# Running maximum's small operations ahead of the last low part on GpSimd, in two attention layers

## The chip, the cores and the metric

The kernel runs on one core of a Trainium2 chip as one program. The metric is device microseconds of one execution: median 3432.34 us of three runs (3430.48 to 3435.28). A core has TensorE (matrix products into PSUM), VectorE, ScalarE, GpSimd (called POOL in the profile; it cannot read PSUM) and SyncE, which issues DMAs here. Each has a queue of its own that it works through in order; they wait for each other by semaphores.

## The reference

A model of four layers over 128 rows of 256 numbers: each layer adds a cross attention over a context of 12544 rows, a self attention and a feed-forward part. The change touches the cross attention of layers 0 and 1, which have the same shape:

```python
Q = split_heads(norm(x) @ Wq + bq)          # 128 rows, 16 heads of 16
K = split_heads(ctx @ Wk + bk)              # 12544 keys
V = split_heads(ctx @ Wv + bv)
attn = softmax(Q @ K.T / 4, axis=-1)        # 16 x 128 x 12544
x = x + (attn @ V) @ Wo + bo
```

All of it is float32. The kernel reaches that precision by splitting operands into an upper part and the low part that is left (`hi`, `lo`), and adding the products of the parts.

## The kernel before

`narrow_attention` does this once for layer 0 (tiles named `l0x_...`) and once for layer 1 (`l1x_...`). The keys come in 14 chunks of 896, and a chunk in 7 tiles of 128. Each engine has a function `slots(i, st, ...)` with seven slots t = 0 to 6. The slots of step st do two things interleaved: the probabilities and sums of chunk st, and the preparation of chunk st+1 (its keys, values and maxima). There is a step -1 that only prepares, a loop of six trips with two steps each (`Fori`), and two last steps.

In slot t TensorE does: two of the four key products in slots 0 and 1 (key), value(t) of the next chunk (line 591), some of the 32 products from which maxima are taken (top, line 631), between them the scores of tile t+1 in two halves (lines 654 and 658), then sums(t), the products of probabilities and values (line 684). In slot 6 it does value(6), shift (line 641), a key of the chunk after the next, scores of tile 0 of the next chunk, sums(6), and another key. Keys, values, tops and shift share a ring of three PSUM banks: each waits until the piece three places earlier has been read out (`ring_free`).

VectorE takes the low parts of keys (klo, line 476) and values (vrest, line 486), the maxima (line 497; the last one is followed by line 501, which joins them with the running maximum and signals `top_ready`), the low part of one half of the probabilities (plo, line 515), and in layer 0 an absolute maximum of the context (line 529). How many maxima fall into each slot is the tuple `TOPS`.

ScalarE takes the upper parts: of the context (chi, line 374), keys (khi, line 381) and values (line 388), the factor keep = exp(fall), and for both halves of a tile exp into p (line 404) and again into phi (line 405).

GpSimd splits values further (value_parts, lines 297 and 300; v(t) below), takes the context's low part (lower, clo, line 289) in slots 2 and 4, the low part of the other half of the probabilities (plo(t), line 307), and scales the sums (line 337). In slot 6 it does step_max: with the new running maximum it forms fall = old - new (line 316), negated (line 317) and, by lines 321, 324, 327 and 330, three bfloat16 columns of the negated maximum. TensorE's shift turns these columns into rows; VectorE copies them from PSUM (line 508), and the scores of the next chunk start from them. GpSimd's order around this place is: slot 5: value_parts(5), plo(6); slot 6: value_parts(6), step_max, plo(0) of the next chunk.

Ahead of the steps VectorE splits the weights (line 150 casts, line 151 subtracts), while GpSimd takes the low part of the first chunk; then VectorE forms the split queries (`q_ready`), and TensorE waits for all weights and for the queries before step -1.

Of the kernel before, what the change touches and what calls it, by code (L numbers as in the profile page):

```python
# [13 lines left out]
F32 = mybir.dt.float32  # L14
# [11 lines left out]
DT = D // P  # L26
# [121 lines left out]
def split(nc, out_hi, out_lo, src, chain):  # L148

    chain(nc.vector.tensor_copy(out_hi, src))  # L150
    return nc.vector.tensor_tensor(out_lo, src, out_hi.bitcast(F32), ALU.subtract)


def narrow_attention(core, name, wq, wk, wv, wo, bq, bk, bv, bo, scale):
# [13 lines left out]
    nc = core.nc  # L168
    heads, dh = 16, 16
    per = heads // DT  # L170
    LOOPS = NCH // 2
    VW = 3 * dh + 1
    AW = 2 * dh + 1
    UW = per * P
    ACC, RING0, RINGS = 4, 5, 3
    FIRST = name == "l0x"
    TOPS = (5, 6, 6, 6, 5, 4, 0)
    PMAX = 2 * heads
    LAST = TPC - 1

# [32 lines left out]
    with Scope(core, name) as s:  # L213
# [26 lines left out]
        columns = lambda k: mcols[:].rearrange("p (u j) (r n) -> p u r j n", u=2, r=2)[:, :, :, :, k]  # L240
        ps = core.psum
        ident = core.ident()
        (ones_ready, weights_split, q_in_psum, q_ready, hi_ready, lo_ready, ctx_seen, k_in_psum, khi_ready,
         v_in_psum, v1_ready, rest_ready, v2_ready, v_ready, top_in_psum, ring_free, top_ready, max_step, columns_ready,
         shift_in_psum, fall_ready, keep_ready, acc_scaled, acc_free, st_full, phi_ready, plo_ready, plo_pool,
         pv_done, o_ready, oT_in_psum, oT_ready, y_in_psum, chain_sem, pool_chain, ctx_in) = s.signals(
            "ones_ready weights_split q_in_psum q_ready hi_ready lo_ready ctx_seen k_in_psum khi_ready "
            "v_in_psum v1_ready rest_ready v2_ready v_ready top_in_psum ring_free top_ready max_step columns_ready "
            "shift_in_psum fall_ready keep_ready acc_scaled acc_free st_full phi_ready plo_ready plo_pool "
            "pv_done o_ready oT_in_psum oT_ready y_in_psum chain_sem pool_chain ctx_in")  # L250
# [3 lines left out]

        def count(i, per_step, extra):

            return i * (2 * per_step) + extra

        def tile(st, t):

# [14 lines left out]
        def _(pool):  # L275
# [5 lines left out]
            pool.sem_inc(acc_free, 1)  # L281
            chain(nc.gpsimd.memset(mcols[:], 0.0))
            chain(nc.gpsimd.memset(acc[:], 0.0))
            chain(nc.gpsimd.memset(maxima[:], -3.0e38))

            def lower(i, c, k):

                pool.wait_ge(hi_ready, i * (4 * DT) + (2 * (DT * c + k) + 2))
# [21 lines left out]
            def step_max(i, st):  # L310

                b = st % 2
                at = count(i, 4, 4 * st)
                old, new = maxima[:, b, :, 2], maxima[:, 1 - b, :, 2]
                pool.wait_ge(top_ready, count(i, 1, st + 1))
                nc.gpsimd.tensor_tensor(fall[:, b], old, new, ALU.subtract).then_inc(fall_ready, 1)
                nc.gpsimd.tensor_tensor(negated[:], core.shift_row(heads), new, ALU.subtract).then_inc(max_step, 1)
                if st > 0:
                    pool.wait_ge(shift_in_psum, count(i, 2, 2 * st))
                pool.wait_ge(max_step, at + 1)  # L320
                nc.gpsimd.tensor_tensor(columns(0), by_rows(negated[:]), by_rows(zeros[:, 0:heads]),
                                        ALU.add).then_inc(max_step, 1)
                pool.wait_ge(max_step, at + 2)
                nc.gpsimd.tensor_tensor(by_rows(rest[:]), by_rows(negated[:]), columns(0),
                                        ALU.subtract).then_inc(max_step, 1)
                pool.wait_ge(max_step, at + 3)
                nc.gpsimd.tensor_tensor(columns(1), by_rows(rest[:]), by_rows(zeros[:, 0:heads]),
                                        ALU.add).then_inc(max_step, 1)
                pool.wait_ge(max_step, at + 4)
                nc.gpsimd.tensor_tensor(columns(2), by_rows(rest[:]), columns(1),  # L330
                                        ALU.subtract).then_inc(columns_ready, 1)

            def acc_scale(i, st):

# [5 lines left out]
            def slots(i, st, more, loads):  # L340

                for t in range(TPC):
                    if more:
                        value_parts(i, st + 1, t)
                    if loads and t in (2, 4):
                        lower(i, st + 2, t // 2 - 1)
                    if t == LAST and more:
                        step_max(i, st + 1)
                        prob_rest(i, st + 1, 0)
                    elif st >= 0 and t < LAST:  # L350
                        prob_rest(i, st, t + 1)
                    if t == 1 and st >= 0:
                        acc_scale(i, st)

            for k in range(DT):
                lower(0, 0, k)
            slots(0, -1, True, True)
            with pool.Fori(0, LOOPS - 1) as i:
                for st in range(2):
                    slots(i, st, True, True)  # L360
            for st in range(2):
                slots(LOOPS - 1, st, st == 0, False)

        @block.scalar
        def _(act):
            norm.scalar(act)

            def upper(i, c, n):

                k, cols = n // 2, slice((n % 2) * BLK, (n % 2 + 1) * BLK)  # L370
                act.wait_ge(ctx_in, i * 32 + 16 * (c + 1))
# [35 lines left out]
            def slots(i, st, more, more2, loads):  # L407

                for t in range(TPC):
# [13 lines left out]
                    if t == LAST and more2:  # L423
                        key(i, st + 2, 1)

            for n in range(2 * DT):
                upper(0, 0, n)
            key(0, 0, 0)
            key(0, 0, 1)
            slots(0, -1, True, True, True)  # L430
            with act.Fori(0, LOOPS - 1) as i:
                for st in range(2):
                    slots(i, st, True, True, True)
            for st in range(2):
                slots(LOOPS - 1, st, st == 0, False, False)

        @block.vector
        def _(dve):
            chain = Chain(dve, chain_sem)
            chain(nc.vector.memset(onesb[:], 1.0))  # L440
            nc.vector.tensor_copy(identb[:], ident).then_inc(ones_ready, 1)
            chain(nc.vector.memset(v[:, :, :, :, dh:dh + 1].rearrange("p a t h w -> p (a t h) w"), 1.0))
            norm.vector(dve, chain)

            for n, (hi, lo, w) in enumerate(((wkh, wkl, wk), (wvh, wvl, wv))):
                for k in range(DT):
                    last = split(nc, hi[:, k], lo[:, k], w(0, k), chain)
                    if k + 1 < DT:
                        chain(last)
                    elif n == 0:  # L450
                        last.then_inc(weights_split, 1)
                        dve.wait_ge(weights_split, 1)
            last.then_inc(weights_split, 1)
# [71 lines left out]

            def seen(i, c, k):

                dve.wait_ge(ctx_in, i * 32 + 16 * (c + 1))
                return nc.vector.tensor_reduce(ctx_tops[:, bass.ds(i * (2 * DT) + (DT * c + k), 1)], ctxb[:, k], AX.X,
                                               ALU.max, apply_absolute_value=True)  # L530

            def slots(i, st, more, more2, loads):
# [27 lines left out]
            key_rest(0, 0, 0)  # L560
            key_rest(0, 0, 1)
            slots(0, -1, True, True, True)
            with dve.Fori(0, LOOPS - 1) as i:
                for st in range(2):
                    slots(i, st, True, True, True)
            for st in range(2):
                slots(LOOPS - 1, st, st == 0, False, False)

            if FIRST:
                dve.wait_ge(ctx_seen, NCH * DT)  # L570
# [14 lines left out]
        def _(pe):  # L585
# [102 lines left out]
            def slots(i, st, more, more2):  # L688

                for t in range(TPC):  # L690
# [2 lines left out]
                    groups3 = halves(t) if more else ((), (), ())  # L693
                    if t < 2 and more:
                        key(i, st + 1, t + 2)
                    if more:
                        value(i, st + 1, t)
                    if t == LAST and more:
                        shift(i, st + 1)
                    if t == LAST and more2:  # L700
# [15 lines left out]
                last = products(ps[:, 4, hf * P:(hf + 1) * P],  # L716
                                [(wq(0, k, hf), norm.xnT[:, k, :]) for k in range(DT)])
            last.then_inc(q_in_psum, 1)
            pe.wait_ge(weights_split, 1)
            key(0, 0, 0)  # L720
            key(0, 0, 1)
            pe.wait_ge(ones_ready, 1)
            pe.wait_ge(weights_split, 2)
            pe.wait_ge(q_ready, 1)
            slots(0, -1, True, True)
            with pe.Fori(0, LOOPS - 1) as i:
                for st in range(2):
                    slots(i, st, True, True)
            for st in range(2):
                slots(LOOPS - 1, st, st == 0, False)  # L730

            pe.wait_ge(o_ready, 1)
            for k in range(DT):
# [2279 lines left out]
```

## Time and profile before

| what | value |
|---|---|
| median of three runs | 3432.34 us |
| profiled execution | 3433.92 us |
| its span, first to last instruction | 3432.1 us |
| TensorE busy over the span | 2799.4 us, 82% |
| VectorE | 2230.0 us, 65% |
| ScalarE | 1920.7 us, 56% |
| GpSimd | 1204.9 us, 35% |

The shares are means over stages with different limits. The two cross attentions that the change touches lie at about 9.7 to 794 us and 889.7 to 1667 us of the span. Times in rows are microseconds from the start of the span; the granted clock (PEclk) is that of TensorE, as a share of full speed.

### The profile page before, as it was taken

How to read it: one execution, taken by the hardware profiler on the slowest of the kernel's cores; microseconds unless marked ns; L12 is line 12 of the kernel's file. 1: busy time of each engine (PE TensorE's matmuls, PEld its weight loads, DVE VectorE, ACT ScalarE, POOL GpSimd, SP SyncE). 2: the span in 40 equal slices, each digit the busy share in tenths (PEclk: the TensorE clock that was granted, in tenths of full speed). 3: DMA queues.
4: the chain of work that ended last, by engine and by line, in shares of the span. 5: the costliest groups of instructions: out<-in, count | busy, mean ns of one | idle time of the engine just before them, and what ended most of it. 6: DMA issues, size and time to landing. Idle time of an engine off the chain costs nothing. (4 is left out here: it accounts for less than half of the span.)

```text
span 3432.1 us, 84090 instructions
## 1 busy us (share of the span) xinstructions
PE 2799.4 (82%) x32394; PEld 2166.1 (63%) x32394; DVE 2230.0 (65%) x3882; ACT 1920.7 (56%) x2960; POOL 1204.9 (35%) x1353
## 2 busy tenths in 40 slices
PE   6887878885788888888567774499999999999995
PEld 4666666663466666666423563287878787878874
DVE  6766767664566767767332585577777777777773
ACT  2665656662165666656400381176767676767772
POOL 3756657561256656656201230311111111111110
PEclk8998999996599999989689885599999999999997
DMA  2000000001000000000188451100000000000002
GB/s 105 23 12 23 12 23 23 12 2 46 32 13 23 12 23 23 12 23 2 52 326 331 133 171 68 32 13 13 13 14 13 13 13 13 13 13 13 2 2 80
DMA packets 33148, 153.39 MB, mean 45 GB/s; under 512 B 3328, under 2 KB 3584, under 8 KB 27392
## 3 DMA queue, kind: packets, MB, share of 16 engines
q1 hardware_dynamic: 30720, 141.63, 11.5%
q0 software_dynamic: 2048, 6.29, 0.6%
q8 instruction: 288, 4.72, 0.6%
q14 instruction: 92, 0.75, 0.1%
HBM read 147.78 MB, written 0.13 MB: 43 GB/s over the span
## 5 line engine op out<-in xcount | busy, mean ns | idle before, releaser
L1124 DVE TENSOR_TENSOR l3x_plo<-l3x_p,l3x_phi 128x512 f16<-128x512 f32 x392 | 290.6, 741 | 119.6 <-ACT l3x_phi L985 114.5
L307 POOL TENSOR_TENSOR l0x_plo<-l0x_p,l0x_phi 128x1024 f16<-128x1024 f32 x98 | 225.6, 2302 | 244.5 <-ACT l0x_phi L405 244.4
L307 POOL TENSOR_TENSOR l1x_plo<-l1x_p,l1x_phi 128x1024 f16<-128x1024 f32 x98 | 221.7, 2262 | 239.2 <-ACT l1x_phi L405 239.1
L984 ACT ACTIVATE l3x_p<-psum,l3x_unscale 128x512 f32<-128x512 f32 x392 | 269.3, 687 | 42.6 <-PE psum L1279 37.6
L877 POOL TENSOR_TENSOR l3x_negated<-l3x_shift,l3x_maxima 128x4 f32<-128x4 f32 x56 | 33.0, 590 | 716.7 <-DVE l3x_maxima L1110 716.7
L985 ACT ACTIVATE l3x_phi<-psum,l3x_unscale 128x512 f16<-128x512 f32 x392 | 267.3, 682 | 0.0
L404 ACT ACTIVATE l0x_p<-psum 128x1024 f32<-128x1024 f32 x196 | 201.2, 1027 | 112.2 <-PE psum L658 80.4
L404 ACT ACTIVATE l1x_p<-psum 128x1024 f32<-128x1024 f32 x196 | 201.2, 1027 | 107.4 <-PE psum L658 76.0
L497 DVE TENSOR_REDUCE l0x_maxima<-psum 128x1 f32<-128x448 f32 x448 | 248.0, 617 | 19.6 <-DVE l0x_vrest L486 13.5
L497 DVE TENSOR_REDUCE l1x_maxima<-psum 128x1 f32<-128x448 f32 x448 | 247.8, 617 | 18.6 <-DVE l1x_vrest L486 13.1
L1106 DVE TENSOR_REDUCE l3x_maxima<-psum 128x1 f32<-128x448 f32 x448 | 256.6, 614 | 0.3 <-PE psum L1253 0.2
L1206 PE MATMUL psum<-l3x_wvh,l3x_chi 128*128 128x256 f32 x784 | 246.6, 315 | 3.3 <-DVE l3x_maxima L1106 2.7
L959 ACT ACTIVATE l3x_khi<-psum 128x448 f16<-128x448 f32 x224 | 121.9, 544 | 192.7 <-PE psum L1206 192.6
L1091 DVE TENSOR_TENSOR l3x_klo<-psum,l3x_khi 128x448 f16<-128x448 f32 x224 | 139.8, 625 | 138.1 <-ACT l3x_khi L959 137.0
L1206 PE MATMUL psum<-l3x_wvl,l3x_chi 128*128 128x256 f32 x784 | 222.9, 284 | 0.0
L1206 PE MATMUL psum<-l3x_wvh,l3x_clo 128*128 128x256 f32 x784 | 222.8, 284 | 0.0
L966 ACT ACTIVATE l3x_v<-psum 128x256 f16<-128x256 f32 x392 | 152.7, 389 | 122.1 <-PE psum L1206 115.9
L1292 PEld LDWEIGHTS psum<-l3x_v,l3x_phi 128*128 128x128 f16 x1568 | 141.4, 96 | 109.6 <-issue 54.5
L1292 PE MATMUL psum<-l3x_v,l3x_phi 128*128 128x65 f16 x1568 | 188.1, 195 | 25.1 <-DVE l3x_plo L1124 20.8
L405 ACT ACTIVATE l0x_phi<-psum 128x1024 f16<-128x1024 f32 x196 | 200.4, 1023 | 0.0
L405 ACT ACTIVATE l1x_phi<-psum 128x1024 f16<-128x1024 f32 x196 | 200.4, 1023 | 0.0
L631 PE MATMUL psum<-l1x_khi,l1x_qh 64*128 64x448 f32 x448 | 162.3, 447 | 36.9 <-DVE l1x_maxima L497 19.5
(826 smaller groups left out, 9849.4 us busy)
## 6 DMA issues: line engine op xcount, KB each, us to landing
l1f_up<-w_up SPq DMA_DIRECT2D x32, 1024.0 KB, 11.5
l1f_down<-w_down SPq DMA_DIRECT2D x32, 512.0 KB, 10.5
l0x_ctx<-ctxT SPq DMA_DIRECT2D x14, 896.0 KB, 4.7
l1x_ctx<-ctxT SPq DMA_DIRECT2D x14, 896.0 KB, 4.7
l2x_ctx<-ctxT SPq DMA_DIRECT2D x28, 448.0 KB, 4.1
l2x_ctx<-ctx SPq DMA_DIRECT2D x28, 448.0 KB, 3.5
l3x_ctx<-ctxT SPq DMA_DIRECT2D x14, 896.0 KB, 4.7
l3f_w<-mlps SPq DMA_DIRECT2D x3, 2180.0 KB, 8.4
```

The costliest lines, as they stand in the source:

```text
L307: nc.gpsimd.tensor_tensor(plo[:, at % 2, UW:2 * UW], p32[:, 1], phi[:, at % 2, UW:2 * UW], ALU.subtract).then_inc(plo_pool, 1)
L404: nc.scalar.activation(p32[:, u], src, ACT.Exp)
L405: nc.scalar.activation(phi[:, at % 2, u * UW:(u + 1) * UW], src, ACT.Exp).then_inc(phi_ready, 1)
L497: nc.vector.tensor_reduce(maxima[:, st % 2, h, blk:blk + 1], ps[:, RING0 + at % RINGS, 0:BLK], AX.X, ALU.max).then_inc(ring_free, 1)
L631: nc.tensor.matmul(out[:, 0:BLK], qh[rows, h // per, m * P:(m + 1) * P], khi[rows, st % 2, h // per, blk * BLK:(blk + 1) * BLK], start=Tru ...
L966: nc.scalar.activation(v[:, st % 2, t, :, 0:dh], ps[:, RING0 + at % RINGS, 0:D].rearrange("p (h w) -> p h w", h=heads), ACT.Copy).then_inc ...
L984: nc.scalar.activation(shape(p32[:, at % 2]), src, ACT.Exp, scale=unscale[:, g:g + 1])
L985: nc.scalar.activation(shape(phi[:, at % 2]), src, ACT.Exp, scale=unscale[:, g:g + 1]).then_inc(phi_ready, 1)
L1106: nc.vector.tensor_reduce(maxima[:, st // groups % 2, st % groups, n // 2, n % 2:n % 2 + 1], ps[:, RING0 + at % RINGS, 0:BLK], AX.X, ALU.m ...
L1124: nc.vector.tensor_tensor(plo[:, at % 2], p32[:, at % 2], phi[:, at % 2], ALU.subtract).then_inc(plo_ready, 1)
L1206: last = nc.tensor.matmul(out, lhsT, rhs, start=(n == 0), stop=(n == len(pairs) - 1))
L1292: nc.tensor.matmul(out, phi[:, at % 2, cols], v[:, b, t, h, 0:AW], start=(t == 0 and h == 0), stop=True, skip_group_check=True)
```

## The change

On GpSimd step_max moves from slot 6 (behind value_parts(6)) to slot 5 (behind value_parts(5), ahead of plo(6)). Within it, fall moves from first to last. The 32 maxima of a step are spread over slots 6,6,6,6,6,2,0 instead of 5,6,6,6,5,4,0. In the preparation the weights' upper parts are cast by ScalarE, the first chunk's low part and the first fill of `maxima` move from GpSimd to VectorE, and TensorE waits for key weights, value weights and queries one after the other, each ahead of its first use. `BODY = 2` and `LOOPS = (NCH - 2) // BODY` give the loops the same two steps and six trips as before; `count` says the same with other names.

```diff
-    LOOPS = NCH // 2
+    BODY = 2
+    LOOPS = (NCH - 2) // BODY
...
-    TOPS = (5, 6, 6, 6, 5, 4, 0)
+    TOPS = (6, 6, 6, 6, 6, 2, 0)
...
             chain(nc.gpsimd.memset(acc[:], 0.0))
-            chain(nc.gpsimd.memset(maxima[:], -3.0e38))
...
                 pool.wait_ge(top_ready, count(i, 1, st + 1))
-                nc.gpsimd.tensor_tensor(fall[:, b], old, new, ALU.subtract).then_inc(fall_ready, 1)
                 nc.gpsimd.tensor_tensor(negated[:], core.shift_row(heads), new, ALU.subtract).then_inc(max_step, 1)
...
                 nc.gpsimd.tensor_tensor(columns(2), by_rows(rest[:]), columns(1),
                                         ALU.subtract).then_inc(columns_ready, 1)
+                nc.gpsimd.tensor_tensor(fall[:, b], old, new, ALU.subtract).then_inc(fall_ready, 1)
...
+                    if t == LAST - 1 and more:
+                        step_max(i, st + 1)
                     if t == LAST and more:
-                        step_max(i, st + 1)
                         prob_rest(i, st + 1, 0)
                     elif st >= 0 and t < LAST:
                         prob_rest(i, st, t + 1)
...
-            for k in range(DT):
-                lower(0, 0, k)
             slots(0, -1, True, True)
...
+            for hi, w in ((wkh, wk), (wvh, wv)):
+                for k in range(DT):
+                    nc.scalar.activation(hi[:, k], w(0, k), ACT.Copy).then_inc(weights_upper, 1)
             for n in range(2 * DT):
                 upper(0, 0, n)
...
             nc.vector.tensor_copy(identb[:], ident).then_inc(ones_ready, 1)
+            chain(nc.vector.memset(maxima[:], -3.0e38))
...
             for n, (hi, lo, w) in enumerate(((wkh, wkl, wk), (wvh, wvl, wv))):
+                dve.wait_ge(weights_upper, DT * (n + 1))
                 for k in range(DT):
-                    last = split(nc, hi[:, k], lo[:, k], w(0, k), chain)
...
+                    nc.vector.tensor_tensor(lo[:, k], w(0, k), hi[:, k].bitcast(F32),
+                                            ALU.subtract).then_inc(weights_split, 1)
+            for k in range(DT):
+                dve.wait_ge(hi_ready, 2 * k + 2)
+                nc.vector.tensor_tensor(clo[:, 0, k], ctxb[:, k], chi[:, 0, k].bitcast(F32),
+                                        ALU.subtract).then_inc(lo_ready, 1)
             dve.wait_ge(q_in_psum, 1)
...
+                    if st < 0 and t == 0:
+                        pe.wait_ge(weights_split, 2 * DT)
                     if more:
                         value(i, st + 1, t)
+                    if st < 0 and t == 0:
+                        pe.wait_ge(q_ready, 1)
...
-            pe.wait_ge(weights_split, 1)
+            pe.wait_ge(weights_split, DT)
             key(0, 0, 0)
             key(0, 0, 1)
             pe.wait_ge(ones_ready, 1)
-            pe.wait_ge(weights_split, 2)
-            pe.wait_ge(q_ready, 1)
```

## Rows read from the trace of the kernel before

**Rows 1.** The page's first line: span and instructions.

```profile
span 3432.1 us, 84090 instructions
```

**Rows 2.** Waits of TensorE, 0 to 1700 us: us in total, times, longest.

```profile
PE psum L641 <- POOL l0x_mcols L330: 75.6, 14, 5.5
PE psum L641 <- POOL l1x_mcols L330: 70.9, 14, 5.2
PE psum L631 <- DVE l1x_maxima L497: 19.5, 57, 0.4
...
```

**Rows 3.** Stretch: length; busy PE, PEld, DVE, ACT, POOL; PEclk; DMA share, GB/s.

```profile
113.67:120.14 6.47, 0.95 (x12) 0.74 (x9) 1.74 (x3) 1.16 (x2) 5.12 (x9) 0.88 0.43 142
```

**Rows 4.** Timeline of GpSimd, 160 to 173 us: start, duration, instruction [idle before].

```profile
161.00 3.11 POOL L307 TENSOR_TENSOR l0x_plo<-l0x_p,l0x_phi 128x1024 f16<-128x1024 f32 x1
...
164.78 0.68 POOL L300 TENSOR_TENSOR l0x_v<-l0x_vrest,l0x_v 128x256 bf16<-128x256 f32 x1
166.81 2.44 POOL L307 TENSOR_TENSOR l0x_plo<-l0x_p,l0x_phi 128x1024 f16<-128x1024 f32 x1 [1.35 <-ACT l0x_phi L405]
...
169.93 0.66 POOL L300 TENSOR_TENSOR l0x_v<-l0x_vrest,l0x_v 128x256 bf16<-128x256 f32 x1
...
170.74 0.23 POOL L317 TENSOR_TENSOR l0x_negated<-consts,l0x_maxima 128x16 f32<-128x16 f32 x1
...
172.03 0.27 POOL L330 TENSOR_TENSOR l0x_mcols<-l0x_rest,l0x_mcols 128x16 bf16<-128x16 f32 x1
```

**Rows 5.** Timeline of TensorE at the same place.

```profile
166.64 0.28 PE L591 MATMUL psum<-l0x_wvl,l0x_chi 128*128 128x256 f32 x1
172.42 1.03 PE L641 MATMUL psum<-l0x_identb,l0x_mcols 128*128 128x128 bf16 x8 [5.50 <-POOL l0x_mcols L330]
```

**Rows 6.** Timeline of VectorE at the same place.

```profile
162.68 2.22 DVE L497 TENSOR_REDUCE l0x_maxima<-psum 128x1 f32<-128x448 f32 x4 [0.23 <-DVE l0x_vrest L486]
164.93 0.20 DVE L501 TENSOR_REDUCE l0x_maxima<-l0x_maxima 128x16 f32<-128x48 f32 x1
165.06 1.09 DVE L529 TENSOR_REDUCE l0x_ctx_tops<-l0x_ctx 128x896 f32 x1
```

**Rows 7.** Busy time by stretch, shift to value(0); columns as in rows 3.

```profile
120.14:130.05 9.91, 9.91 (x93) 7.90 (x94) 4.13 (x6) 5.03 (x7) 0.81 (x1) 0.74 0.01 2
227.63:236.76 9.13, 9.13 (x92) 7.50 (x93) 4.06 (x6) 5.03 (x7) 0.74 (x1) 0.81 0.01 2
...
172.42:184.47 12.05, 10.19 (x93) 8.01 (x93) 4.48 (x6) 5.03 (x7) 2.13 (x1) 0.78 0.01 3
```

**Rows 8.** Timeline of TensorE at granted clock 1.00: scores, keys, value(0).

```profile
125.95 0.39 PE L658 MATMUL psum<-l0x_ql,l0x_khi 64*128 64x512 f32 x2
130.05 0.28 PE L591 MATMUL psum<-l0x_wvh,l0x_chi 128*128 128x256 f32 x1
...
155.23 0.40 PE L654 MATMUL psum<-l0x_m3row,l0x_onesb 64*128 64x512 bf16 x2
...
156.16 0.46 PE L631 MATMUL psum<-l0x_khi,l0x_qh 64*128 64x448 f32 x1
```

**Rows 9.** Timeline of GpSimd and VectorE, preparation of layer 0.

```profile
15.89 4.42 POOL L289 TENSOR_TENSOR l0x_clo<-l0x_ctx,l0x_chi 128x896 fp32r<-128x896 f32 x2 [3.90 <-ACT l0x_chi L374]
16.21 2.18 DVE L151 TENSOR_TENSOR l0x_wvl<-weights,l0x_wvh 128x256 fp32r<-128x256 f32 x1
18.42 2.04 DVE L150 CAST l0x_wvh<-weights 128x256 fp32r<-128x256 f32 x1
...
20.50 0.43 DVE L151 TENSOR_TENSOR l0x_wvl<-weights,l0x_wvh 128x256 fp32r<-128x256 f32 x1
```

**Rows 10.** End of a loop's trip: timeline of TensorE, and stretch behind it.

```profile
182.66 0.47 PE L591 MATMUL psum<-l0x_chi,l0x_wkh 128*128 128x448 f32 x1 [1.86 <-DVE l0x_klo L476]
...
183.38:186.80 3.42, 3.42 (x16) 3.04 (x14) 0.98 (x2) 1.45 (x3) 0.00 (x0) 0.50 0.00 0
```

**Rows 11.** Busy time by stretch: slot 3, with six maxima; columns as in rows 3.

```profile
148.04:154.05 6.01, 5.45 (x84) 4.13 (x81) 5.58 (x9) 3.99 (x6) 5.93 (x5) 1.00 0.00 0
```

More of the change, by code:

```diff
@@ L242, in narrow_attention @@
         ident = core.ident()
-        (ones_ready, weights_split, q_in_psum, q_ready, hi_ready, lo_ready, ctx_seen, k_in_psum, khi_ready,
+        (ones_ready, weights_upper, weights_split, q_in_psum, q_ready, hi_ready, lo_ready, ctx_seen, k_in_psum, khi_ready,
          v_in_psum, v1_ready, rest_ready, v2_ready, v_ready, top_in_psum, ring_free, top_ready, max_step, columns_ready,
@@ L246, in narrow_attention @@
          pv_done, o_ready, oT_in_psum, oT_ready, y_in_psum, chain_sem, pool_chain, ctx_in) = s.signals(
-            "ones_ready weights_split q_in_psum q_ready hi_ready lo_ready ctx_seen k_in_psum khi_ready "
+            "ones_ready weights_upper weights_split q_in_psum q_ready hi_ready lo_ready ctx_seen k_in_psum khi_ready "
             "v_in_psum v1_ready rest_ready v2_ready v_ready top_in_psum ring_free top_ready max_step columns_ready "
@@ L255, in count @@
         def count(i, per_step, extra):
-            return i * (2 * per_step) + extra
+            return i * (BODY * per_step) + extra
         def tile(st, t):
@@ L283, in _ @@
             chain(nc.gpsimd.memset(acc[:], 0.0))
-            chain(nc.gpsimd.memset(maxima[:], -3.0e38))
             def lower(i, c, k):
-                pool.wait_ge(hi_ready, i * (4 * DT) + (2 * (DT * c + k) + 2))
+                pool.wait_ge(hi_ready, count(i, 2 * DT, 2 * (DT * c + k) + 2))
                 nc.gpsimd.tensor_tensor(clo[:, c % 2, k], ctxb[:, k], chi[:, c % 2, k].bitcast(F32),
@@ L353, in slots @@
                         acc_scale(i, st)
-            for k in range(DT):
-                lower(0, 0, k)
             slots(0, -1, True, True)
-            with pool.Fori(0, LOOPS - 1) as i:
-                for st in range(2):
+            with pool.Fori(0, LOOPS) as i:
+                for st in range(BODY):
                     slots(i, st, True, True)
             for st in range(2):
-                slots(LOOPS - 1, st, st == 0, False)
+                slots(LOOPS, st, st == 0, False)
         @block.scalar
@@ L370, in upper @@
                 k, cols = n // 2, slice((n % 2) * BLK, (n % 2 + 1) * BLK)
-                act.wait_ge(ctx_in, i * 32 + 16 * (c + 1))
+                act.wait_ge(ctx_in, count(i, 16, 16 * (c + 1)))
                 if c > 1:
@@ L430, in _ @@
             slots(0, -1, True, True, True)
-            with act.Fori(0, LOOPS - 1) as i:
-                for st in range(2):
+            with act.Fori(0, LOOPS) as i:
+                for st in range(BODY):
                     slots(i, st, True, True, True)
             for st in range(2):
-                slots(LOOPS - 1, st, st == 0, False, False)
+                slots(LOOPS, st, st == 0, False, False)
         @block.vector
@@ L445, in _ @@
             for n, (hi, lo, w) in enumerate(((wkh, wkl, wk), (wvh, wvl, wv))):
+                dve.wait_ge(weights_upper, DT * (n + 1))
                 for k in range(DT):
-                    last = split(nc, hi[:, k], lo[:, k], w(0, k), chain)
[L448 to L453, printed above, removed]
+                    nc.vector.tensor_tensor(lo[:, k], w(0, k), hi[:, k].bitcast(F32),
[4 more added lines that the diff above has]
+                                        ALU.subtract).then_inc(lo_ready, 1)
             dve.wait_ge(q_in_psum, 1)
@@ L526, in seen @@
             def seen(i, c, k):
-                dve.wait_ge(ctx_in, i * 32 + 16 * (c + 1))
-                return nc.vector.tensor_reduce(ctx_tops[:, bass.ds(i * (2 * DT) + (DT * c + k), 1)], ctxb[:, k], AX.X,
+                dve.wait_ge(ctx_in, count(i, 16, 16 * (c + 1)))
+                return nc.vector.tensor_reduce(ctx_tops[:, bass.ds(i * (BODY * DT) + (DT * c + k), 1)], ctxb[:, k], AX.X,
                                                ALU.max, apply_absolute_value=True)
@@ L562, in _ @@
             slots(0, -1, True, True, True)
-            with dve.Fori(0, LOOPS - 1) as i:
-                for st in range(2):
+            with dve.Fori(0, LOOPS) as i:
+                for st in range(BODY):
                     slots(i, st, True, True, True)
             for st in range(2):
-                slots(LOOPS - 1, st, st == 0, False, False)
+                slots(LOOPS, st, st == 0, False, False)
             if FIRST:
@@ L722, in _ @@
             pe.wait_ge(ones_ready, 1)
-            pe.wait_ge(weights_split, 2)
-            pe.wait_ge(q_ready, 1)
             slots(0, -1, True, True)
-            with pe.Fori(0, LOOPS - 1) as i:
-                for st in range(2):
+            with pe.Fori(0, LOOPS) as i:
+                for st in range(BODY):
                     slots(i, st, True, True)
             for st in range(2):
-                slots(LOOPS - 1, st, st == 0, False)
+                slots(LOOPS, st, st == 0, False)
             pe.wait_ge(o_ready, 1)
```

## The prediction

> **What bounds the kernel now.** I read the waits of TensorE over both stages first, then the timeline around the longest of them, then the busy time by stretch. The profiled execution took 3433.92 us, with a span of 3432.1 us [rows 1]; it lies 1.6 us above the median of 3432.34 us.
>
> In the list of waits one pair stands apart: the matmuls of line 641 (shift, which brings the new maxima into PSUM) waited for GpSimd's last column write (line 330) 14 times in each stage, 75.6 and 70.9 us together, 146.5 us, 5.2 us each [rows 2]. The next kind, TensorE's waits for VectorE's maxima in layer 1, has 19.5 us over 57 waits. The reader should see that this is one wait per step, at one place.
>
> The stretch from value(6) of a step to its shift shows that nothing covers it: of 6.47 us TensorE is busy 0.95, VectorE 1.74, ScalarE 1.16, GpSimd 5.12 [rows 3]. GpSimd alone works while the rest stands. Its timeline tells with what [rows 4]: v of tile 5 ends at 165.46; then it idles 1.35 us for ScalarE, subtracts plo(6) from 166.81 to 169.25, makes v of tile 6 until 170.59, and only then does the six small operations of step_max: fall, and from 170.74 to 172.30 the five that make the columns. TensorE had ended value(6) at 166.92 and starts shift at 172.42, after 5.50 us [rows 5]. Yet VectorE had the new maxima at 165.13 [rows 6]. So the chain that ends last is plo(6), v(6), step_max on GpSimd, in queue order and not by data: step_max needs neither of the first two.
>
> The stall has a second price. The stretches after it show a granted clock of 0.74 to 0.81, not 1.00 [rows 7]: about half of that time runs at 1.2 GHz, the lower level, before it returns to 2.4.
>
> **Change, part by part.**
>
> *A, step_max moved.* It now stands behind v(5) and ahead of plo(6). Its first instruction waits for the maxima (165.13 or a little earlier), GpSimd is free at 165.46, and the five operations take 172.30 - 170.74 = 1.56 us [rows 4], so the columns are there at 167.02 and shift at 167.14, with the 0.12 us between the last write and the matmul as now. TensorE is done with value(6) at 166.92. Of the 5.50 us some 0.22 are left. Behind the new wait are queued plo(6), v(6) and plo(0) of the next step; ScalarE's second half of probs(0) and TensorE's sums(6) wait for plo(6). It starts at 167.2 instead of 166.81 and ends by 169.7 at the duration of now; sums(6) comes at about 170.9 (below), so 1.2 us of slack cover it. If they were gone, each us late costs a us per step. fall goes last: keep (ScalarE) needs it only after the key behind shift, 2 us later; without that cover it would cost the 0.2 us of one such operation. Two of the 28 steps are the first of a layer, where no plo(6) stands in the queue; I take off 3 us for both. A = 146.5 - 28 x 0.22 - 3 = 137 us.
>
> *B, the clock after the shift.* From shift to value(0) of the next step now take 9.91 and 9.13 us (10.19 busy in a step that loops back, which idles besides) [rows 7]; 9.3 stands for the 24 middle steps. At 2.4 GHz, from rows at that level [rows 8]: scores of one half 0.93 (155.23 to 156.16), both 1.86; from the end of the scores at 126.3 to value(0) at 130.05 (sums and two keys) 3.75, of which a key is about 1.25. Shift is 0.5 (half of its 1.03 [rows 5]), and then scores wait for the two copies on VectorE, 1.3 us after half a shift: 1.85 in all, a little more than shift and key together. 1.85 + 1.86 + 3.75 = 7.46, a gain of 1.85, for these 24 and the last step of each layer: B = 48 us. Nothing covers it on the other side: ScalarE's probs follow the scores one to one as they do now, and the keys' low parts follow ScalarE.
>
> *C, preparation.* GpSimd's two clo subtractions of 2.2 us each run beside VectorE's split of the weights, and there one subtraction takes 2.18 us where another takes 0.43, and a cast takes 2.04 [rows 9]. The casts go to ScalarE, which waits for the first chunk then, and the clo subtractions to VectorE. Removed from VectorE: 1.75 of excess and the cast of 2.04. Added: two subtractions of 128x896, which VectorE does not do now; between 0.43 (128x256) and 2.2 (GpSimd's) each, nearest the 1.09 of its reduction over as many elements [rows 6], so 1.1. Net 1.6 us a layer, with the quick casts gone about 2: C = 4 us, bounds -1 and 9. The memset of maxima on VectorE (0.2 us or less) lies before the norm in the same gap. The waits split finer (key parts, then value parts, then q) let TensorE do two keys earlier; they hold nothing up that was free before. The load of the second chunk is released earlier by the same 2 us, and needed later, at no gain.
>
> *D, the spread 6,6,6,6,6,2,0.* Same 32 maxima. One more in slot 0 and in slot 4, two fewer in slot 5. A maximum takes VectorE 0.55 us (2.22 for 4 [rows 6]). In slot 0 VectorE has gaps; TensorE gets one matmul and perhaps a wait for the ring, between 0 and 0.55 us; I take 0.3. Slots 4 and 5 together: VectorE is even or 0.55 ahead, but sums(5) must wait for plo(5), which GpSimd ends at 164.11 [rows 4], and step_max for v(5) behind it. So what slot 5 gains turns into a wait ahead of sums(5) and another ahead of shift, and the time of shift stays 167.14. D = -0.3 x 26 = -8 us. BODY and LOOPS are other names for the same trip counts: nothing.
>
> Sum: 137 + 48 + 4 - 8 = 181 us; 3433.9 - 181 = 3252.9, and 1.6 less against the median: **3251 us**.
>
> **Rivals.**
>
> 1. *The clock falls again.* Two short waits now stand within 4 us: up to 1.2 us ahead of sums(5) (its scores no longer have maxima between them) and some 0.2 to 0.7 ahead of shift. For it: at the end of a loop's trip TensorE idles 1.86 us ahead of 182.66, and from 183.38 to 186.80 the clock reads 0.50 [rows 10]. Against: TensorE's waits for the maxima, of up to 0.4 us [rows 2], stand in slots whose clock reads 1.00 [rows 11]. Price: B is lost, and something ahead of it; 48 us: 3299 us. The Trainium skill ("TensorE: Matmul & The Clock Gate", section "A second HAM failure mode: psum-queue depth-cycling") says that frequent short idles between groups of matmuls, as a kernel cycles through PSUM buffers, can make the clock swing between its levels; by that rule this rival would be the likeliest, and by the rows, where only the longer idles show it, it isn't.
>
> 2. *VectorE and GpSimd set the pace of the middle slots.* In a slot with six maxima VectorE is busy 5.58 of 6.01 us and GpSimd 5.93 [rows 11]. If the two moved maxima cost their full 0.55 each and slot 5 gives nothing back, D becomes 1.1 x 26 = 29 us and the time 3272 us. Against: slot 0 has room on VectorE.
>
> 3. *The stall moves to plo(6) and the kernel gets slower.* step_max waits in order; were the maxima late, plo(6), v(6) and the next plo(0) would stand behind it, and sums(6) and probs(0) with them. The point from which it decides: from 165.46 on each us that the maxima are late moves the columns and plo(6), and so costs a us of the step; the gain of some 6.8 us (5.28 + 1.85 - 0.3) is used up when they come at 172.3, 7.2 us later than now, and each us beyond costs 28 us: at 2 us beyond, 3490 us. For it: the wait is new in that place. Against: the maxima are there at 165.13, before GpSimd is free.
>
> 4. *Half of the stall stays.* GpSimd works without a gap up to 165.46; if the move of maxima into slot 4 makes plo(5) run longer beside VectorE (3.11 us there, against 2.44 for plo(6) [rows 4]; it is the row that starts at 161.00), the columns come some 2 us later: 26 x 2 = 52 us, 3303 us.
>
> 5. *The loop's end no longer lowers the clock*, since less idle time stands around it: ten such steps (12.05 less 1.86 idle is 10.19, a little over the others [rows 7], and 3.42 us at half speed [rows 10]) give back 1.7 us each: 3234 us.
>
> **How the numbers follow.** Forecast 45%, rival 1 22%, rival 2 11%, rival 4 9%, rival 5 10%, rival 3 3%. Few of these are apart by more than 50 us. Range: from rival 5 with C at its better end (3225) to rival 4 (3305), which leaves out rival 3 and the case that rivals 1 and 4 add up. What a measurement of this kernel can tell is about 0.2%, 7 us; all but rival 3 are far beyond: faster 0.96, within 0.2% 0.01, slower 0.03.
>
> **What would show it.** A: in the waits of TensorE line 641 for GpSimd falls from 146.5 us to 15 or less; step_max stands ahead of plo(6) in the timeline, with its first operation right behind v(5). B: the granted clock from shift to value(0) is 1.00, and that stretch 7.5 us; 9 us there is rival 1. C: the first value of layer 0 comes some 2 us earlier. D: value(0) to value(1) grows by 0.3 us; a slot 4 longer by 0.55 with slot 5 no shorter is rival 2. A wait of sums(6) for plo(6), or of step_max for the maxima beyond a few tenths, is rival 3. From shift to shift a step of layer 0 took 52.3 us (120.14 to 172.42), and 55.2 with the loop's end (172.42 to 227.63) [rows 7]; they become 45.5 and 48.4. The prediction is wrong if the step stays above 48 us without the loop's end.

## The result, and the profile after

The changed kernel took 3316.59 us (median; 3302.63 to 3329.99), the kernel before 3432.81 us on the same chip. The ratio is 0.9661, with a 95% interval of 0.9608 to 0.9714: 116 us gained, where 181 were forecast, and above the range. The four times are two pairs, 3302.6 and 3304.6, 3328.6 and 3330.0; the shorter pair lies at the upper end of the range (3225 to 3305). The profiled execution, 3329.99 us, is one of the longer pair. The 25 us between the pairs most likely lie in a stage that the change does not touch (last point of this section); no execution of the shorter pair was profiled, so this is not shown for them.

First line of the page of the changed kernel (to compare with [rows 1]), its clock row (granted clock in 40 equal slices of the span, 9 for 90% or more), and the clock row of the kernel before:

```profile
span 3328.2 us, 84092 instructions
...
PEclk7999999985899998997787875799999999999997
PEclk8998999996599999989689885599999999999997
```

Summed from the trace, the cross stages of layers 0 and 1 became 67.5 and 65.0 us shorter (800.4 to 732.9, 784.5 to 719.5; counted from the end of the stage before, in layer 0 from the start of the span), 132.5 together. Of the 103.9 us between the two profiled executions (3433.92 and 3329.99) the rest is the feed-forward of layer 1, 25.9 us longer, and 2.7 of small differences elsewhere.

The waits of TensorE, 0 to 1640 us (total, times, longest), answer to [rows 2]; shift is now line 644:

```profile
PE psum L644 <- POOL l0x_mcols L329: 30.4, 14, 2.3
PE psum L644 <- POOL l1x_mcols L329: 29.0, 14, 2.2
```

The wait ahead of shift fell from 146.5 us to 59.4, not to 15 or less: 2.2 to 2.3 us are left in each of the 24 middle steps, where 0.22 had been forecast. What fills them shows the timeline of all engines around one shift (start, duration, [idle before]), which answers to [rows 4] to [rows 6]:

```profile
149.25 3.12 POOL L307 TENSOR_TENSOR l0x_plo<-l0x_p,l0x_phi 128x1024 f16<-128x1024 f32 x1
152.14 0.20 DVE L504 TENSOR_REDUCE l0x_maxima<-l0x_maxima 128x16 f32<-128x48 f32 x1
...
153.05 0.67 POOL L300 TENSOR_TENSOR l0x_v<-l0x_vrest,l0x_v 128x256 bf16<-128x256 f32 x1
...
153.26 1.54 DVE L518 TENSOR_TENSOR l0x_plo<-l0x_p,l0x_phi 128x1024 f16<-128x1024 f32 x1
153.68 1.22 POOL L316 TENSOR_TENSOR l0x_negated<-consts,l0x_maxima 128x16 f32<-128x16 f32 x1
153.77 0.28 PE L594 MATMUL psum<-l0x_wvl,l0x_chi 128*128 128x256 f32 x1
155.95 0.27 POOL L329 TENSOR_TENSOR l0x_mcols<-l0x_rest,l0x_mcols 128x16 bf16<-128x16 f32 x1
156.14 0.23 POOL L331 TENSOR_TENSOR l0x_fall<-l0x_maxima 128x16 f32<-128x16 f32 x1
156.33 2.13 POOL L307 TENSOR_TENSOR l0x_plo<-l0x_p,l0x_phi 128x1024 f16<-128x1024 f32 x1
156.35 1.03 PE L644 MATMUL psum<-l0x_identb,l0x_mcols 128*128 128x128 bf16 x8 [2.30 <-POOL l0x_mcols L329]
```

The move did what the diff says: the small operations stand ahead of plo(6), fall behind the columns, the maxima (152.34) are there long before GpSimd is free (153.72), and plo(6) starts at 156.33. Two things are new. TensorE ends value(6) at 154.05, 2.2 us before GpSimd's last column write (156.22), and `negated` took 1.22 us instead of 0.23 [rows 4]: a low part on VectorE (line 518) runs beside it and ends at 154.80, `negated` at 154.90. In layer 1 the held operation is another, the last of v(5), 1.53 instead of 0.67:

```profile
915.32 1.61 DVE L518 TENSOR_TENSOR l1x_plo<-l1x_p,l1x_phi 128x1024 f16<-128x1024 f32 x1
915.92 1.53 POOL L300 TENSOR_TENSOR l1x_v<-l1x_vrest,l1x_v 128x256 bf16<-128x256 f32 x1
```

Busy time by stretch of the changed kernel (columns as in [rows 3]): one stretch from value(0) to shift, three from shift to value(0), which answer to [rows 7], and the whole feed-forward of layer 1:

```profile
118.15:156.35 38.20, 33.47 (x478) 25.66 (x476) 32.36 (x51) 28.59 (x37) 29.50 (x28) 0.98 0.05 15
...
208.07:217.15 9.08, 9.08 (x92) 7.07 (x93) 4.12 (x6) 5.15 (x7) 4.52 (x5) 0.81 0.12 50
306.91:314.49 7.58, 7.58 (x93) 6.27 (x93) 4.07 (x6) 5.03 (x7) 4.15 (x5) 1.00 0.15 60
1016.65:1024.23 7.58, 7.58 (x92) 6.28 (x93) 4.07 (x6) 5.03 (x7) 4.15 (x5) 1.00 0.01 2
...
1583.10:1810.50 227.40, 172.92 (x753) 87.19 (x753) 55.87 (x140) 14.15 (x32) 17.29 (x32) 0.78 0.64 250
```

The stretch of 7.58 us at clock 1.00 is the forecast one of 7.46, but only these two of the 14 middle steps without a loop's end (7 in each layer) have it; the others take 8.9 to 10.2 us at a clock that falls behind the wait. The last row is to be compared with the same stage of the kernel before, where the same matmuls run at a higher clock:

```profile
1714.30:1915.80 201.50, 147.04 (x754) 70.07 (x753) 55.86 (x140) 14.16 (x32) 17.34 (x32) 0.93 0.73 282
```

### The profile page after: what moved, and what is told of

It is laid out like the page before. It is cut to its first block and busy times, and to the rows that moved or that the text cites. A ratio compares the mean times of both kernels' runs of the same rounds, so it can differ in the third digit from the quotient of the medians.

```text
span 3328.2 us, 84092 instructions
## 1 busy us (share of the span) xinstructions
PE 2801.7 (84%) x32394; PEld 2168.9 (65%) x32394; DVE 2215.3 (67%) x3880; ACT 1918.5 (58%) x2968; POOL 1213.4 (36%) x1347
## 5 line engine op out<-in xcount | busy, mean ns | idle before, releaser
L1211 PE MATMUL psum<-l3x_chi,l3x_wkh 128*128 128x448 f32 x448 | 175.1, 391 | 21.1 <-DVE l3x_klo L1096 6.0
```

The costliest lines, as they stand in the source:

```text
L1211: last = nc.tensor.matmul(out, lhsT, rhs, start=(n == 0), stop=(n == len(pairs) - 1))
```

## The experiments

Theory: the wait that remains lowers the clock behind it, and it has two sources, about 1 us each: the spread ends value(6) earlier while shift does not move, and VectorE's low part holds one GpSimd operation. Rivals: the clock falls for what runs behind shift, whatever the wait; or the spread and the preparation cost the time. Means below are over the 7 middle steps of a layer without a loop's end; "gap" is the wait of TensorE ahead of shift. For the changed kernel, layer 0 and layer 1: gap 2.30 and 2.18, shift to value(0) 9.00 and 9.12, value(0) to shift 38.66 and 38.80; for the kernel before 5.52 and 5.19, 9.54 and 9.26, 43.35 and 42.66.

**spread_back.** The changed kernel with the old spread of the maxima.

```diff
-    TOPS = (6, 6, 6, 6, 6, 2, 0)
+    TOPS = (5, 6, 6, 6, 5, 4, 0)
```

> The changed kernel with the maxima spread 5,6,6,6,5,4,0 again; all else as changed. Theory 1 (the short slot 5 brings value(6) forward to a shift that waits for GpSimd's plo(5), v(5) and step_max all the same, so TensorE idles 2.2 to 2.3 us there and the clock falls behind it): value(6) comes 1.3 us later, the wait ahead of shift falls below 1 us, the clock stays at 1.00 behind it in most steps, shift to value(0) falls from 9.1 to some 7.6 us, and the kernel takes some 40 us less than the changed one: 3275 us. Rival (the early maxima are what lets step_max start on time): the columns come later, and the time goes up from 3317 to 3330 us or more.

Measured: 3282.52 us (3269.99 to 3298.76), ratio 0.9572 (0.9531 to 0.9612). Waits of TensorE:

```profile
PE psum L644 <- POOL l0x_mcols L329: 16.3, 14, 1.3
PE psum L644 <- POOL l1x_mcols L329: 15.8, 14, 1.2
```

Two stretches from shift to value(0) of that kernel, one of each kind:

```profile
107.77:116.77 9.00, 9.00 (x92) 7.38 (x93) 4.06 (x6) 5.03 (x7) 4.12 (x5) 0.82 0.22 85
205.71:213.29 7.58, 7.58 (x92) 6.27 (x93) 4.07 (x6) 5.03 (x7) 4.14 (x5) 1.00 0.25 101
```

The gap is 1 us shorter (1.26 and 1.15), value(0) to shift the same (38.79 and 38.52), and 11 of the 14 steps now take 7.6 us: what the spread took out of slot 5 had become wait. Without the spread the stretch from value(0) to shift stays the same to within 0.3 us, so almost all of the 34 us (by the medians, and by the two cross stages of the profiles) came through the clock.

**fill.** The changed kernel, with 15 matmuls of constant tiles, whose result is not used, in the wait ahead of shift.

```diff
+                out = free(i, piece(st - 1, "shift", LAST, 0))
+                for j in range(FILL):
+                    nc.tensor.matmul(out[:, 0:D], wkh[:, 0, 0:P], wvh[:, 0, :], start=True, stop=True)
                 pe.wait_ge(columns_ready, ...)
```

> The changed kernel with 15 matmuls of 128x256 from constant tiles put ahead of the wait for the columns, into the bank that shift then overwrites: they add no result, only keep TensorE busy for some 1.7 us of the 2.2 to 2.3 us that it waits. Theory 1 (the idle time ahead of shift is what lowers the clock behind it): the granted clock between shift and value(0) is 1.00, that stretch falls from 9.1 to 7.6 us in steps without the loop's end, and the kernel takes 3275 us, although it does more work. Rival 2 (the clock falls for other reasons, such as the waits of sums(5) and the loop's end): no change, 3317 us, or more if the added matmuls delay shift.

Measured: 3273.67 us (3270.86 to 3295.77), ratio 0.9552 (0.9516 to 0.9589). Stretches from shift to value(0):

```profile
110.23:117.81 7.58, 7.58 (x92) 6.26 (x93) 4.06 (x6) 5.03 (x7) 4.20 (x5) 1.00 0.14 54
...
206.77:214.35 7.58, 7.58 (x92) 6.28 (x93) 4.07 (x6) 5.03 (x7) 4.22 (x5) 1.00 0.15 58
```

All 14 such steps take 7.58 us at 1.00, with the useful work in the same order at nearly the same times (value(0) to shift 39.05 and 38.79, 0 to 0.4 more; 0.3 to 0.5 us of idle time are left ahead of shift). So it is the idle time ahead of shift that lowers the clock, not the work behind it. Steps with a loop's end, where TensorE waits a second time, still show clocks of 0.86 to 1.00 there.

**max_first.** The changed kernel with step_max one place further ahead.

```diff
+                    if t == LAST - 1 and more:
+                        step_max(i, st + 1)
                     if more:
                         value_parts(...)
-                    if t == LAST - 1 and more:
-                        step_max(i, st + 1)
```

> The changed kernel with step_max also ahead of v(5) in GpSimd's queue (slot 5: step_max, v(5), plo(6)). VectorE has the maxima within 0.1 us of the end of plo(5). Theory 1: step_max no longer stands behind v(5) (1.35 us, 2.2 where VectorE's plo(6) collides), columns come some 1.4 to 2.2 us earlier, the wait ahead of shift falls below 0.8 us, the clock stays up, and the step is 3 to 3.8 us shorter: 3225 to 3245 us. Rival 2 (clock falls anyway): only the wait is gained, 3265 us. Rival 3 (GpSimd's chain is not what shift waits for): 3317 us.

Measured: 3234.91 us (3231.71 to 3235.43), ratio 0.9417 (0.9401 to 0.9432). Of its timeline, the operation on VectorE and the one on GpSimd that it holds:

```profile
199.55 1.22 DVE L518 TENSOR_TENSOR l0x_plo<-l0x_p,l0x_phi 128x1024 f16<-128x1024 f32 x1
199.66 1.23 POOL L326 TENSOR_TENSOR l0x_mcols<-l0x_rest,consts 128x16 bf16<-128x16 f32 x1
```

The stretch from that shift to value(0):

```profile
201.36:208.94 7.58, 7.58 (x93) 6.28 (x94) 4.14 (x7) 5.03 (x7) 5.42 (x7) 1.00 0.29 111
```

Gap 1.03 and 0.93, value(0) to shift 37.33 and 37.34, shift to value(0) 7.58 and 7.68. So the two operations of v(5) had been one more piece of the chain that stood there by queue order alone. The collision stays: a column operation of 0.26 takes 1.23.

**max_first_plo_late.** max_first, with VectorE's share of plo(6) behind the copies that follow shift.

```diff
+                        if st >= 0:
+                            prob_rest(i, st, LAST)
...
-                    elif st >= 0 and t < LAST:
+                    elif st >= 0 and (t < LAST - 1 or t == LAST - 1 and not more):
```

> step_max ahead of v(5), as in the run before, and VectorE's plo(6) behind the copies of shift instead of ahead of v(6)'s rest. Theory (VectorE's plo(6) holds up the first operation of step_max, which takes 1.2 us instead of 0.23): from negated to the last column 1.56 us instead of 2.5, the wait ahead of shift falls from 1.0 to 0.1 us, 26 steps of 0.9 us: 3211 us. Rival (plo(6) comes too late for the next probabilities, which reuse its input): the time goes back to 3235 us or over, with ScalarE waiting for VectorE's plo.

Measured: 3235.33 us (3231.66 to 3260.76), ratio 0.9439 (0.9399 to 0.9479). The same column operation, and TensorE behind shift:

```profile
196.70 0.26 POOL L326 TENSOR_TENSOR l0x_mcols<-l0x_rest,consts 128x16 bf16<-128x16 f32 x1
...
198.55 0.48 PE L596 MATMUL psum<-l0x_chi,l0x_wkh 128*128 128x448 f32 x1 [0.49 <-DVE l0x_vrest L489]
```

Its stretch from that shift to value(0):

```profile
197.44:205.87 8.43, 7.82 (x92) 6.31 (x93) 6.10 (x7) 5.12 (x9) 5.63 (x6) 1.00 0.35 111
```

Without the neighbour the operation takes 0.26 again and the columns come 1.56 us after `negated` starts, not 2.53: the collision is shown. The gap is 0.06, and value(0) to shift 36.2 and 36.4. But behind shift VectorE is now busy 6.10 us instead of 4.14 and TensorE idles 0.61 at full clock; 0.8 of the 1.1 us is given back, and the kernel is no different from max_first.

**key_ahead.** The changed kernel with one of slot 6's two key products (for the chunk after next) ahead of shift instead of behind it, to use the wait for work that is needed.

```diff
-            order += [("shift", t, 0), ("shift", t, 1), ("key", t, 0), ("key", t, 1)]
+            order += [("key", t, 0), ("shift", t, 0), ("shift", t, 1), ("key", t, 1)]
...
```

> The changed kernel with the key of the chunk after the next ahead of shift instead of behind it, on TensorE and VectorE and in the ring's order. It fills 1.25 us of the wait with work that is needed anyhow. Theory 1: the wait ahead of shift falls from 2.2 to about 1.0 us and the clock stays up; shift to value(0) loses the key (1.25 us) and the slow clock, the copies of shift come a little later because the key's low part is ahead of them on VectorE: 2 to 2.5 us a step, 3255 us. Rival 2 (clock falls anyway): about 0.7 us a step, 3297 us.

Measured: 3283.19 us (3271.80 to 3297.31), ratio 0.9574 (0.9542 to 0.9606). Waits of TensorE:

```profile
PE psum L661 <- DVE l1x_m3row L513: 18.0, 14, 2.2
PE psum L661 <- DVE l0x_m3row L513: 17.9, 14, 2.0
...
PE psum L648 <- POOL l0x_mcols L331: 14.5, 13, 1.3
```

The gap went to 1.1 and 1.0 us, and 10 of 14 steps run at 1.00. The stretch behind shift, one key shorter, stays at 7.58 or more: the key had covered the copies of the shifted rows, and the scores (line 661) now wait 1.3 us for them. My expectation counted the key as gained; it missed.

**prep_alone and spread_alone.** The kernel before with only the new preparation, and with only the new spread.

```diff
-    TOPS = (5, 6, 6, 6, 5, 4, 0)
+    TOPS = (6, 6, 6, 6, 6, 2, 0)
```

> The kernel before with the changed preparation alone (weights' upper parts on ScalarE, first low part and maxima's fill on VectorE, finer waits); step_max and the spread as before. My term C said 4 us less for both layers, bounds -1 and 9; the changed kernel's trace has the first value of layer 0 2.9 us earlier, so 5 to 7 us: 3427 us. Rival (the earlier keys only wait longer at the first maxima): 3433 us.

> The kernel before with the maxima spread 6,6,6,6,6,2,0 alone; step_max stays behind v(6). My term D said 8 us more. Theory 1 (a shorter slot 5 brings scores(6) and value(6) forward; with step_max behind plo(6) and v(6), shift waits for GpSimd): GpSimd's 1.35 us of idle time ahead of plo(6) shrinks, so shift comes up to 1 us earlier, and the wait ahead of it stays over 5 us: 3410 to 3425 us. Rival (the two moved maxima cost their full 0.55 us each): 3441 to 3460 us.

Measured against 3436.42 us: 3424.94 (3420.40 to 3430.86), ratio 0.9966 (0.9952 to 0.9980), and 3424.93 (3422.91 to 3425.73), 0.9966 (0.9953 to 0.9978). Both gain some 11.5 us. TensorE's first value in prep_alone, where the kernel before has it at 30.58:

```profile
27.56 0.55 PE L593 MATMUL psum<-l0x_wvh,l0x_chi 128*128 128x256 f32 x1 [3.10 <-DVE l0x_klo L478]
```

Waits ahead of shift in spread_alone, to compare with [rows 2]:

```profile
PE psum L641 <- POOL l0x_mcols L330: 81.5, 14, 6.1
PE psum L641 <- POOL l1x_mcols L330: 79.7, 14, 6.1
```

In prep_alone the first value comes 3.0 us earlier and the layers are 3.4 and 6.0 us shorter. In spread_alone the gap grew by 0.40 and 0.59 us a step, yet shift came 0.67 and 0.34 earlier after value(0): the work ahead of it got about 1 us shorter (1.07 and 0.93), and about half of that became wait. Neither edit costs time in the kernel before, so that rival falls.

**max_first_spread_back.** max_first with the old spread (edit as in spread_back).

> step_max ahead of v(5), with the maxima spread 5,6,6,6,5,4,0 again. It asks whether the spread is worth anything once step_max stands first. Theory (with step_max first, the columns follow the last maximum, and the spread brings that forward): the maxima come some 0.7 us later (two more in slot 5, one fewer ahead of it), and the two further maxima hold value(6) back; value(0) to shift grows by 0.5 to 1 us a step: 3250 to 3260 us in place of 3235. Rival (the spread only costs, as putting it back in the changed kernel gained 34 us): 3210 to 3235 us.

Measured: 3251.14 us (3248.71 to 3255.03), ratio 0.9466 (0.9450 to 0.9482). The stretch behind shift is 7.6 in all 14 steps, and at clock 1.00 with either spread; value(0) to shift is 38.42 and 38.26, 1.0 more than in max_first. Once step_max waits for neither plo(6) nor v(5), the spread is worth some 16 us; with step_max where the change puts it, it costs time (spread_back).

**max_first_body4, max_first_body6, all_body4.** max_first with loop bodies of 4 and 6 steps, and max_first_plo_late with 4; fewer steps then end in a loop's end.

```diff
-    BODY = 2
+    BODY = 6
```

> step_max ahead of v(5), and four steps in a loop's trip instead of two (BODY = 4, three trips). A step with the loop's end takes 10.6 us from shift to value(0) where others take 7.6, in the run before; 6 of the 10 such steps go: 18 us less than 3235, 3217 us. Rival (the end of a trip costs more with twice the instructions to load, or code loading shows up elsewhere): no gain, 3235 us or more.

> step_max ahead of v(5), six steps in a trip, two trips: one loop's end a layer instead of two with four steps. Theory (each loop's end costs 2.7 us and perhaps a fall of the clock): 2 x 2.7 = 5 us less than with four steps, 3209 us against its quicker runs of 3214 and 3217. Rival (longer trips have instructions to fetch that show): equal or more.

> step_max ahead of v(5), VectorE's plo(6) behind the copies of shift, and four steps in a trip. The late plo(6) gained 0.1 to 0.3 us in steps without the loop's end and lost 0.3 in those with it; four steps a trip leave 4 of those of 10. So 2 to 5 us under the run with four steps and plo(6) where it was; against that run's quicker pair of 3214 and 3217 us, 3209 to 3213.

Measured: 3228.07 us (3213.82 to 3241.62), 3216.33 (3202.34 to 3230.06) and 3217.78 (3217.32 to 3245.39); ratios 0.9407 (0.9370 to 0.9443), 0.9354 (0.9314 to 0.9393) and 0.9371 (0.9355 to 0.9387). In the profiled executions layer 0's cross stage is 699.5 us in max_first, 687.1 with 4 and 686.9 with 6. With 4 steps all steps that lost their loop's end take 7.6 us behind shift instead of 10.6 (mean); with 6 steps two of the 22 steps without a loop's end take 9.0 and 9.1, at a clock of 0.83 and 0.81. These are the lowest times of the study. The times of each kernel lie in two groups some 25 us apart, as those of the changed kernel do (with 4 steps 3214 and 3217 beside 3239 and 3242, with 6 steps 3202 and 3204 beside 3229 and 3230), so which of 4 and 6 is better stays open.

**ffn_fill.** The changed kernel, with four matmuls whose result is not used ahead of each wait for hact in the feed-forward of layer 1.

```diff
-                pe.wait_ge(hact_ready, q + 1)
...
+                for _ in range(4):
+                    nc.tensor.matmul(ps[:, 2, 0:D], ident, norm.xnT[:].rearrange("p k t -> p (k t)"),
+                                     start=True, stop=True)
+                pe.wait_ge(hact_ready, q + 1)
```

> The changed kernel with four matmuls that add no result in the feed-forward layer of layer 1, which the change does not touch: they keep TensorE busy for about 1.7 of the 2.13 us that it waits for VectorE, eight times. In the changed kernel's profiled execution that layer took 227 us at a granted clock of 0.78 where the kernel before took 201.5 at 0.93, with the same waits of the same length. Theory (idle time of TensorE, by how it happens to fall, lowers the clock there, and that is the two values of about 3303 and 3329 us): filled, the layer takes 201 us or less in the profile, and the runs lie together near 3300 us. Rival (something else lowers the clock in that layer, such as the transfers beside it): the runs still fall into two groups some 25 us apart.

Measured: 3300.28 us (3294.72 to 3310.36), ratio 0.9615 (0.9594 to 0.9635). The stage as one stretch:

```profile
1579.60:1779.50 199.90, 160.87 (x817) 81.43 (x817) 55.84 (x140) 14.15 (x32) 17.29 (x32) 0.94 0.73 284
```

The waits for hact in this stage, in the changed kernel and in the kernel before:

```profile
PE psum L1417 <- DVE l1f_hact L2229: 17.0, 8, 2.1
PE psum L1412 <- DVE l1f_hact L2224: 17.0, 8, 2.1
```

With the added matmuls the stage takes 199.9 us at clock 0.94, and none of five times lies near 3329. That fits idle time of TensorE as what lets the stage settle at the low clock in some executions: changed and unchanged kernel have the same 17.0 us of waits for hact there, and profiled executions of this study show the stage at 200 to 201.5 us or at 223.5 to 227.5, nothing between. It is not proof, with five times. What decides which of the two an execution takes is open; the times of the kernel before (3428 to 3441 over all comparisons) show no second group.

## Why the prediction was right or wrong

**The bound** was read rightly: a chain on GpSimd by queue order, not by data. Moving it gave the gain: spread_back, which is the change without the spread, took 151 us off, where the preparation alone took 11.5 off the kernel before. And max_first gained more by the same reasoning carried one step further, to v(5), which the prediction had left in the chain as given.

**B failed**, and of the steps of the forecast this one missed by most. Over the 24 middle steps 44 us (24 x 1.85) were forecast for the clock, 8 came: the 7 steps without a loop's end became 0.53 us shorter each in layer 0 and 0.14 in layer 1, the 5 with one 0.07 and 0.63. The length at full clock was right (7.58 us against 7.46). What was wrong is that the clock would be there throughout, behind a wait taken as gone: the sum took 0.22 us of wait as given, and its argument against rival 1 weighed idles of up to 0.4 us, where 2.2 to 2.3 came. After an idle of that length the clock fell in 12 of 14 steps, after 1.1 to 1.3 us (spread_back) in 3 of 14, after 0.9 to 1.05 (max_first) in none of 14, and fill, which takes most of the idle away, keeps 1.00 in all 14. The Trainium skill ("TensorE: Matmul & The Clock Gate", section "A second HAM failure mode: psum-queue depth-cycling") says that frequent short idles between groups of matmuls can make the clock swing between its levels; the trace agrees in that, with one idle of 2.2 us in a step of 47 us.

Rival 1, that the clock falls again, is thus what happened, but that its 3299 us lie beside the shorter pair at 3303 is partly luck: it lost all of B and kept A and D, where 36 us of B and 12.5 of A and D were missing, and it expected its idle time ahead of sums(5) (up to 1.2 us, 0.42 came) more than ahead of shift (0.2 to 0.7). The prediction's own sign of being wrong was too loose to tell: from shift to shift, the six steps of layer 0 without a loop's end became 47.2 us on average and the five with one 51.0, below its limit of 48 for the former, but not 45.5 and 48.4.

**A was right in place and mis-sized in its remainder.** Of the wait 74 us went in the 24 steps, not 120. The 2.3 us that remain are the 0.22 of the sum, about 1.1 from the spread (1.0 in spread_back) and 1.0 from the collision (`negated` took 1.22 instead of 0.23). Chain and order were as forecast, and so was the slack of plo(6): TensorE's waits ahead of sums(6) are no longer than before.

**D was wrong for the work and too small for the time.** It forecast 0.3 us more a step, and the work ahead of shift became shorter. Its statement that the time of shift would not change is what spread_back shows (value(0) to shift 38.66 against 38.79 in layer 0, 38.80 against 38.52 in layer 1). But then value(6) ends earlier, and the same amount had to appear in A's remainder; the sum kept value(6) at 166.92. With the spread, slot 4 grew by 0.2 us, and so did slot 0 in the steps with a loop's end; slot 5 shrank from 6.35 to 5.01, and in it sums(5) waited 0.42. Between the kernel before and the changed one the work from value(0) to shift became 1.1 us a step shorter (26 us in the 24 steps). All that the spread saves came back as wait, and the wait then cost the clock: next to spread_back the spread cost 34 us, where D had 8. A and D together came to 100.5 us where 113 were forecast in the 24 steps.

**C was under-sized**: 4 us forecast, with 9 as its upper bound; 9.4 in the two layers of prep_alone's profile, 11.5 by the medians. The subtraction of 128x896 was as forecast (two in 2.09 us on VectorE, 1.1 each).

**Not in the sum at all**: the collision, and the feed-forward of layer 1. The collision is part of A's remainder; 12.5 us short in A and D and 36 in B are the 48.5 us by which the two cross stages stay behind 181, and 26 more come from the untouched stage in the longer pair. Rivals 2, 3 and 4 did not happen as told, though 4 had the right worry: the columns do come later for what VectorE does beside GpSimd, only in another operation (plo(5) took 3.12 us, as before). Rival 5 did not happen in the changed kernel; its idea is what a longer loop body brings.

## What to carry to other kernels

When an engine's clock is a term of the sum, work out the idle time that is left with every other term in it, those that only shift work earlier too: here a saving of 1 us a step turned into wait, and the wait cost 34 us through the clock. When a small chain is moved ahead in an in-order queue, move it ahead of everything that its data does not need, and look at which operation of the neighbouring engine it will then run beside. An edit that costs time in one version (the spread) can gain it in the next, so try it again when the bound has moved.

## What the runs showed of the hardware that was not expected

- TensorE gains from work that nobody uses: 15 idle-filling matmuls a step made the stretch behind shift 7.58 us long instead of 9.0 to 9.1, at 2.4 GHz instead of a mixture with 1.2.
- A subtraction on VectorE that reads two operands holds a GpSimd operation until it ends: 0.23 became 1.22 us, 0.67 became 1.53 and 0.26 became 1.23, the held ones of 0.23 and 0.26 ending 0.10 to 0.12 us after VectorE's. The Trainium skill ("SBUF — State Buffer", section "SBUF: two separate sides") says that the two engines share a pair of ports as an exclusive lock for a whole instruction, taken by VectorE also for operations with two SBUF inputs; the trace agrees.
- The feed-forward of layer 1, which the change does not touch, took about 201 us at a granted clock of 0.93 in some profiled executions and 223.5 to 227.5 us at 0.78 to 0.80 in others, with the same waits for hact. That moves a single time of the kernel by more than the preparation or the spread alone.
